# A chunked delta rule computed by columns instead of by rows, with its decayed products on GpSimd

### What is the reference?

```python
# 16 heads of 128, 64 tokens a core; q, k, v: projection, causal convolution of 4 taps, silu
a, beta, g = sigmoid(x @ Wa + ba), sigmoid(x @ Wb + bb), sigmoid(x @ Wg)
def step(S, t):                       # S: heads x v x k
    q_t, k_t, v_t, a_t, b_t = t       # k_t carries the factor 128 ** -0.5
    err = einsum('bhvk,bhk->bhv', S, k_t) - v_t
    S = a_t[..., None] * S - (b_t[..., None] * err)[..., None] * k_t[:, :, None, :]
    return S, einsum('bhvk,bhk->bhv', S, q_t)
o = scan(step)                        # a decays per v lane
x = x + (layernorm(o) * ln_g + ln_b) * g @ Wo
```

### What does the change do?

Inside a chunk the recurrence goes by columns. As soon as the coefficient of token r is known, its share in all later tokens of the chunk is added to their sums, for v and for o at once: one product (column r of the table e, 2 x 16 heads x (16 - l) numbers a lane, times the coefficient) and one addition, both with all operands in SBUF. There is no aging; instead column r of e is TensorE's row, copied to SBUF by ScalarE and multiplied by the decays between r and each later token by GpSimd (`decayed`), up to 16 tokens ahead. The decay products (the tables `d_first`, `d_last`) are made by GpSimd, for three chunks ahead of the recurrence and for the last one within chunk 1. The two gate units are projected within the first chunk; the a units come first and the v units last. The masked block products move from the recurrence's beginning into chunks 0 and 1. Two of the five groups of expert weights are loaded only after the recurrence, since the tables lie in their place.

```diff
-    UNITS = [(m, s) for m in "vkqag" for s in range(2)]
+    UNITS = [(m, s) for m in "akqvg" for s in range(2)]
     FIRST, RING = 4, 6
+    SLOTS = (0, 1, 2, 3, 4, 5, 0, 1, 4, 5)
+    D_LAST = 6144
...
+    OFF = [s * L - s * (s - 1) // 2 for s in range(L + 1)]
+    TRI = OFF[L]
+    HALF = 2 * L
...
-        v, a, gate = sb("v", [P, HH, T]), sb("a", [P, HH, T]), sb("gate", [P, HH, T])
+        vo = sb("v_and_o", [P, HH, 2, T + 1])
+        a, gate = sb("a", [P, HH, T]), sb("gate", [P, HH, T])
...
-        gh = sb("products", [P, HH, T])
+        gh = sb("products", [P, HH, 2, HALF])
...
+        def e_col(s):
+            return e_area[:, 2 * HH * OFF[s]:2 * HH * OFF[s + 1]].rearrange("p (h i t) -> p h i t", h=HH, i=2)
+
+        def d_cols(s):
+            return d_first[:, :, HH * OFF[s]:HH * OFF[s + 1]].rearrange("p n (h t) -> p n h t", h=HH)
+
+        def d_col(n, s):
+            return d_cols(s)[:, n] if n < NCH - 1 else d_last[:, HH * OFF[s]:HH * OFF[s + 1]].rearrange("p (h t) -> p h t", h=HH)
...
-                sp.wait_ge(lin_full, RING)
+                sp.wait_ge(lin_full, MAIN)
+                next_weights.begin(sp, (1,))
+                sp.wait_ge(lin_full, len(UNITS))
                 sp.dma_start(wo[:], ins["L1_attn_Wo"].rearrange("(h p) n -> p h n", p=P)).then_inc(wo_loaded, 16)
-
-                sp.wait_ge(lin_full, len(UNITS))
-                next_weights.begin(sp, range(3))
                 sp.wait_ge(linT_full, len(UNITS))
                 sp.wait_ge(zb_ready, N_BLOCKS)
-                next_weights.begin(sp, (3, 4))
+                next_weights.begin(sp, (0, 4))
+
+                sp.wait_ge(e_used, T)
+                next_weights.begin(sp, (2, 3))
...
-                        for i in range(2):
-                            last = nc.tensor.matmul(by_step[i * C:(i + 1) * C, h, :], kq[:, i, h, :], kq[:, 0, h, :], start=True, stop=True)
+                        last = nc.tensor.matmul(by_step[:, h], kq[:, 0, h, :], kq[:, :, h, :], start=True, stop=True)
...
-                def row(t):
-
-                    if t >= 3:
-                        pe.wait_ge(row_used, t - 2)
-                    for i in range(2):
-                        last = nc.tensor.matmul(row_ps[t % 3][:, i * HH * L:(i + 1) * HH * L].rearrange("p (h j) -> p h j", h=HH),
-                                                env.ident[:, i * C + t:i * C + t + 1].broadcast_to([P, P]), gh[:, :, of(t // L)], start=True, stop=True)
-                    last.then_inc(row_full, 1)
...
+                def row(r):
+
+                    n, l = divmod(r, L)
+                    if r >= 2:
+                        pe.wait_ge(e_in, r - 1)
+                    at = n % 2 * L
+                    nc.tensor.matmul(row_ps[r % 2][:, 0:2 * HH * (L - l)].rearrange("p (h i t) -> p h i t", h=HH, i=2),
+                                     env.ident[0:C, r:r + 1].broadcast_to([C, P]), gh[0:C, :, :, at + l:at + L], start=True, stop=True).then_inc(row_full, 1)
...
+                    if t + L < T:
+                        row(t + L)
+                    if n == 0 and l in GATE_AT:
+                        i = GATE_AT[l]
+                        pe.wait_ge(*((conv_used, len(CONV)) if i == 0 else (lin_ready, MAIN + 1)))
+                        project(GATE[i], linT_ps[0])
+                    if n == 0 and l in GATE_T_AT:
+                        i = GATE_T_AT[l]
+                        if i:
+                            pe.wait_ge(gate_used, i)
+                        transposes(GATE[i], linT_ps[1])
...
+                def row_copied(r):
+                    l = r % L
+                    act.wait_ge(row_full, r + 1)
+                    if r >= L:
+                        act.wait_ge(e_used, r - L + 1)
+                    nc.scalar.copy(e_col(l).rearrange("p h i t -> p (h i t)"), row_ps[r % 2][:, 0:2 * HH * (L - l)]).then_inc(e_in, 1)
...
+                    if t + L < T:
+                        row_copied(t + L)
+                    if n == 0 and l - 1 in GATE_AT:
+                        line_copied(GATE[GATE_AT[l - 1]], linT_ps[0])
+                    if n == 0 and l - 1 in GATE_T_AT:
+                        i = GATE_T_AT[l - 1]
+                        act.wait_ge(linT_full, GATE[i] + 1)
+                        hs = slice(i * 2 * HU, (i + 1) * 2 * HU)
+                        src = linT_ps[1].rearrange("p (j f t) -> p f j t", j=HU, f=2)
+                        nc.scalar.activation(gate[:, hs].rearrange("p (f j) t -> p f j t", f=2), src, ACT.Sigmoid).then_inc(gate_ready, 1)
+                        act.wait_ge(gate_ready, i + 1)
+                        act.sem_inc(gate_used, 1)
...
+                for s in range(L - 2, -1, -1):
+                    st(nc.gpsimd.tensor_tensor(cf[:, :, :, s], cf[:, :, :, s + 1], a_n[:, :, :, s + 1], ALU.mult))
+                pool.sem_inc(tails_ready, 1)
+
+                pool.wait_ge(lin_full, len(A) + 2)
+                for s in range(L):
+                    last = nc.gpsimd.memset(d_cols(s)[:, :, :, 0:1], 1.0)
+                st(last)
+                for s in range(L - 2, -1, -1):
+                    st(nc.gpsimd.tensor_tensor(d_cols(s)[:, :, :, 1:], d_cols(s + 1), repeat(a_n[:, 0:NCH - 1, :, s + 1:s + 2], 3, L - 1 - s), ALU.mult))
+
+                def whole_decay(n):
+
+                    nc.gpsimd.tensor_tensor(pa[:, :, of(n)], d_col(n, 0), repeat(a[:, :, n * L:n * L + 1], 2, L), ALU.mult).then_inc(pa_ready, 1)
...
+                def decayed(r):
+
+                    n, l = divmod(r, L)
+                    if l == L - 1:
+                        return
+                    pool.wait_ge(e_in, r + 1)
+                    e_ = e_col(l)[:, :, :, 1:]
+                    d_ = repeat(d_col(n, l).rearrange("p h (i t) -> p h i t", i=1)[:, :, :, 1:], 2, 2)
+                    nc.gpsimd.tensor_tensor(e_, e_, d_, ALU.mult).then_inc(e_ready, 1)
+
+                for r in range(L):
+                    decayed(r)
+                whole_decay(1)
+                whole_decay(2)
+                for t in range(T):
+                    n, l = divmod(t, L)
+                    if n and l == 1 and n < NCH - 1:
...
+                    for q_ in blocks_at(t):
+                        if q_ == 0:
+                            pool.wait_ge(zmask_ready, 1)
+                        pool.wait_ge(zb_in, q_ + 1)
+                        nc.gpsimd.tensor_tensor(zb[:, q_], zb[:, q_], zmask[:, (BLOCKS[q_ // NG][1] - 1) * NG + q_ % NG], ALU.mult).then_inc(zb_ready, 1)
+                    if t + L < T:
+                        decayed(t + L)
+                    if n == 1:
+                        s = L - 1 - l
+                        if l == 0:
+                            pool.wait_ge(lin_full, MAIN)
+                            for s in range(L):
+                                last = nc.gpsimd.memset(d_col(NCH - 1, s)[:, :, 0:1], 1.0)
+                            st(last)
+                        else:
+                            st(nc.gpsimd.tensor_tensor(d_col(NCH - 1, s)[:, :, 1:], d_col(NCH - 1, s + 1), repeat(a[:, :, (NCH - 1) * L + s + 1:(NCH - 1) * L + s + 2], 2, L - 1 - s),
+                                                       ALU.mult))
+                        if s == 0:
+                            whole_decay(NCH - 1)
...
-                def output_products(t):
-                    n, l = divmod(t, L)
-                    nc.vector.tensor_tensor(tmp2[:, :, 0:l + 1], cf[:, n, :, 0:l + 1], rows(t)[:, 1, :, 0:l + 1], ALU.mult).then_inc(row_used, 1)
-
-                def output_sum(t):
-                    dve.wait_ge(row_used, t + 1)
-                    return tick(nc.vector.tensor_reduce(o[:, :, t], tmp2[:, :, 0:t % L + 1], X, ALU.add))
-
-
-                for t in range(T):
-                    n, l = divmod(t, L)
-                    cc = cf[:, n]
-                    dve.wait_ge(row_full, t + 1)
-                    if l == 0:
-                        if n:
-                            dve.wait_ge(z_full, n)
-                            dve.wait_ge(pa_ready, 1)
-                            v_, chunk_pa = by_group(v[:, :, of(n)]), by_group(pa[:, :, of(n)])
-                            first = tick(nc.vector.tensor_tensor(v_[:, :, :, 0], v_[:, :, :, 0], z4[:, 0, :, :, 0], ALU.add))
-                            later = tick(nc.vector.tensor_tensor(by_group(tmp[:])[:, :, :, 1:], z4[:, 0, :, :, 1:], chunk_pa[:, :, :, 0:L - 1], ALU.mult))
-                            dve.wait_ge(scan, first)
-                            done = tick(nc.vector.tensor_copy(cc[:, :, 0], v[:, :, t]))
-                            nc.vector.tensor_tensor(by_group(ob[:]), z4[:, 1], chunk_pa, ALU.mult).then_inc(z_used, 1)
-                            dve.wait_ge(scan, later)
-                            later = tick(nc.vector.tensor_tensor(v[:, :, t + 1:t + L], v[:, :, t + 1:t + L], tmp[:, :, 1:], ALU.add))
-                        else:
```

(152 more changed lines are left out.)

296 lines of the change are left out of this document (125 added, 171 removed).

### What does the profiler show before the change?

How to read it: one execution, slowest core, us unless ns; L and a number is a source line. 1 busy time by engine, 2 the same in 40 slices (tenths; PEclk the granted TensorE clock), 3 DMA queues, 4 the chain that set the end, 5 groups by cost and what they waited for, 6 DMA issues and landing times. The chain is left out here.

```text
span 1419.1 us, 18540 instructions; the slowest of 8 cores (1401.4 to 1419.1 us)
## 1 busy us (share of the span) xinstructions
PE 1216.1 (86%) x6692; PEld 799.7 (56%) x6723; DVE 1006.2 (71%) x1957; ACT 462.4 (33%) x718; POOL 515.8 (36%) x457
## 2 busy tenths in 40 slices
PE   4899989999999979997999999755777776898857
PEld 3475675675766757555666666423555453366612
DVE  3587685686696986569676667857898993677831
ACT  2131231232222232222222222225687792631011
POOL 2344343343444534324343334226544541051200
PEclk9899999999999989998999999988999997998979
DMA  8788988979657546313899946477888887985000
GB/s 231 222 219 204 256 241 210 244 238 279 172 162 195 141 117 213 104 45 104 256 281 276 275 143 194 105 234 267 278 270 264 288 284 266 346 247 197 1 5 4
DMA packets 186282, 286.54 MB, mean 202 GB/s; under 512 B 16264, under 2 KB 117256, under 8 KB 186064
## 3 DMA queue, kind: packets, MB, share of 16 engines
q1 hardware_dynamic: 171648, 256.76, 61.4%
q10 hardware_dynamic: 14544, 28.59, 6.9%
HBM read 219.62 MB, written 65.71 MB: 201 GB/s over the span
## 5 line engine op out<-in xcount | busy, mean ns | idle before, releaser
L337 PE MATMUL banks<-kv_w_hi,kv_ctxT_hi 128*128 128x512 f32 x808 | 341.5, 423 | 25.7 <-POOL kv_ctxT_lo L403 17.2
L337 PE MATMUL banks<-kv_w_hi,kv_ctxT_lo 128*128 128x512 f32 x808 | 322.3, 399 | 0.0
L337 PE MATMUL banks<-kv_w_lo,kv_ctxT_hi 128*128 128x512 f32 x808 | 321.8, 398 | 0.0
L418 POOL TENSOR_TENSOR kv_kn<-kv_kn,kv_ks 128x512 f32<-128x512 f32 (+1 forms) x101 | 106.1, 1051 | 383.3 <-DVE kv_kn L467 383.3
L337 PEld LDWEIGHTS banks<-kv_w_hi,kv_ctxT_hi 128*128 128x128 f32 x808 | 155.7, 193 | 90.7 <-issue 62.7
L396 ACT CAST kv_k<-kv_r 128x512 bf16<-128x512 f32 (+1 forms) x101 | 62.1, 615 | 382.5 <-DVE kv_r L475 382.5
L403 POOL TENSOR_TENSOR kv_ctxT_lo<-kv_ctxT,kv_ctxT_hi 128x512 fp32r<-128x512 f32 (+1 forms) x101 | 132.0, 1307 | 147.0 <-ACT kv_ctxT_hi L373 147.0
L337 PEld LDWEIGHTS banks<-kv_w_hi,kv_ctxT_lo 128*128 128x128 f32 x808 | 155.1, 192 | 36.3
L337 PEld LDWEIGHTS banks<-kv_w_lo,kv_ctxT_hi 128*128 128x128 f32 x808 | 156.1, 193 | 28.8 <-issue 1.0
L1672 POOL TENSOR_TENSOR ca_values<-ca_values,ca_v_scale_inv 128x1088 f32<-128x1088 f32 (+1 forms) x48 | 118.9, 2482 | 113.4 <-DMA ca_values<-v_d 103.2
L459 DVE TENSOR_TENSOR kv_kn<-banks,kv_bias 128x512 f32<-128x512 f32 (+1 forms) x101 | 69.3, 686 | 105.7 <-PE banks L337 105.4
(11 more groups left out here) (398 smaller groups left out, 1905.8 us busy)
## 6 DMA issues: line engine op xcount, KB each, us to landing
kv_ctxT<-ctxT SPq DMA_DIRECT2D x50, 512.0 KB, 9.9
v_d<-kv_values SPq DMA_DIRECT2D x25, 1024.0 KB, 8.3
kA_d<-kv_k SPq DMA_DIRECT2D x50, 512.0 KB, 8.0
common<-ctxT SPq DMA_DIRECT2D x24, 1024.0 KB, 16.3
common<-ctx ACTq DMA_DIRECT2D x48, 512.0 KB
common<-kA_d SPq DMA_DIRECT2D x45, 512.0 KB, 6.1
ca_values<-v_d SPq DMA_DIRECT2D x40, 544.0 KB, 5.6
kB_d<-kv_k SPq DMA_DIRECT2D x25, 512.0 KB, 10.1
```

The source lines that it names most:

```text
L337: last = self.env.nc.tensor.matmul(bank, a[:, c, :], b[:, c, f], start=c == 0 and m == 0, stop=c == ND - 1 and m == 2)
L418: nc.gpsimd.tensor_tensor(heads, heads, repeat(self.ks[j % 2][0:n, 0, :].rearrange("p (h a) -> p h a", a=1), 2, HD), ALU.mult).then_inc(se ...
```

### How fast was the old version?

| what | value |
|---|---|
| time, median of 3 runs | 1428.73 us (1418.80 to 1433.49) |
| profiled execution: time, span of its slowest core | 1420.82 us, 1419.1 us |
| busy over the span | PE 1216.1, DVE 1006.2, POOL 515.8, ACT 462.4 us |
| delta rule's stage begins, its recurrence begins | at 1195.3, at 1254.7 us |
| recurrence ends, next stage begins | at 1353.2, at 1374.1 us |
| 1280 to 1300 us: busy DVE, PE, POOL, ACT | 15.94, 19.04, 3.88, 2.66 us |
| 1320 to 1340 us: busy DVE, PE, POOL, ACT | 17.67, 17.02, 2.02, 1.59 us |
| DMA share, 1280 to 1300 us and 1320 to 1340 us | 0.91, 0.00 |

### Faster or slower?

Run time went up by 3.2%.

| | before | after |
|---|---|---|
| time, median | 1423.76 us (4 runs) | 1476.47 us (4 runs) |
| ratio | | 1.0317, 95% interval 1.0190 to 1.0444 |
| profiled execution: span of its slowest core | 1419.1 us | 1465.7 us |
| delta rule's stage, median and range of the 8 cores | 178.0 us (177.9 to 178.8) | 217.1 us (216.3 to 217.4) |
| from the stage's start to the recurrence, core 4 | 59.3 us | 66.1 us |

The kernel is slower by 3.2%. Two of its four runs, 1481.5 and 1531.0 us, fell into a slower state that some executions of any of these kernels show, so the ratio rests on the other two, 1467.4 and 1471.4 us. The stage is counted from its first VectorE operation (the layer norm's statistics) to the same operation of the next stage; within one execution it varies by 1 us between the cores, while the start of the stage varies by 17 us before and 26 us after.

A forecast was written before the change was run, and what follows sets the result against it. VectorE's chain was taken to bound the recurrence: 83 us for three chunks, 10 for chunk starts, 24 for the last chunk, 117 in all, 19 more. With a start 2 to 3 us later, 21 more: 1450 us, range 1412 to 1474.

The forecast's parts named there:

- the recurrence's 117 us: Forecast length of the recurrence: 83 us for three chunks, 10 for chunk starts, 24 for the last chunk; 19 more than before.
- VectorE's chain bounds this stretch: In the recurrence, 98.5 us before the change, VectorE's operations were said to set the time, with everything behind waiting for its end.
- the fixed chain: At the starts of three chunks in the recurrence: some 3.5 us each, 10 us in the sum.
- VectorE and GpSimd exclude each other: In three chunks nearly each of 96 VectorE operations waits 0.6 us for GpSimd before its own 0.26 us: 83 us.
- The undisturbed columns: The recurrence's 128 VectorE operations, if nothing holds them up: 55 us, plus about 5 us between dependent ones.
- The 24 us that the sum had for the last chunk: The recurrence's last chunk, expected to be less disturbed by GpSimd than the other three: 24 us.
- The start: Ahead of the recurrence: gate units gone, v convolutions last, first column through copy and product; start 2 to 3 us later.
- The tail: After the recurrence: the expert weights loaded at its end have 21 us in which to arrive.

### Why was the prediction right in direction and wrong in the price of its steps?

- **Main cause.** The stage of the delta rule got 39 us longer, and the largest part, 15 to 18 us, is TensorE at half its clock. The change cut the row matmuls' contraction from 128 to 64 lanes. In the recurrence TensorE then stayed at a granted clock of 0.50 while busy for 15.93 of 16.00 us; before, it had 0.99. With the contraction put back to 128 lanes, 64 of them zeros, and nothing else changed, the clock came back within the first rows, and the stage took 202.5 instead of 217.1 us. With the gate units also ahead of the recurrence it took 198.8, against 216.3 with the gate units ahead and the rows left at 64 lanes.
- **The direction and the time.** The forecast was slower, 1450 us in a range of 1412 to 1474. The two runs behind the ratio took 1467.4 and 1471.4 us, inside the range; the median of all four, 1476.47 us, is 2.5 us above it. The kernel got slower by 3.2%, about twice the 1.5% of the forecast. The direction came out for a reason that I had only in part, and two errors hid part of each other: of the recurrence's 117 us, 107 were columns and 10 chunk starts, and measured were 91.4 and 39.1.
- **"VectorE's chain bounds this stretch."** This is the step that failed. It came near before the change, where VectorE waited 9.8 us for TensorE within the recurrence. After it, VectorE stood still for 35.4 us at the starts of three chunks, waiting for TensorE, of which I had priced nothing but the fixed chain: some 3.5 us for each chunk start, 10 in the sum, where 39.1 were measured. I never added up TensorE's work: 16 rows ahead, 16 more in the chunk, nine block products and two gate units, in one queue.
- **VectorE and GpSimd exclude each other.** The mechanism was right and its value on the path was not. An addition of 0.29 us took 0.98 and ended 0.14 us after the GpSimd operation beside it. The columns of the first three chunks took 75.3 us in all, 27 more than three times the undisturbed last one; I had expected 83. With memsets that read nothing in place of GpSimd's 60 decayed products (37.9 us of work instead of 51.4) the columns fell by 16 us, but the stage by 4.0: what VectorE gained in chunk 0 it then waited for TensorE. With the rows over 128 lanes and the gate units gone from the chunk the same edit gave 6.1 us, and TensorE was still waited for. By the Trainium skill, "SBUF — State Buffer", section "Who interferes with whom", a VectorE instruction with two SBUF inputs contends with a GpSimd instruction that reads SBUF, and not with one that only writes it; this case agrees, since the write-only memsets brought chunk 0's columns from 25.5 to 16.6 us, and with neither products nor memsets they took 17.1.
- **The undisturbed columns.** I had 55 us for VectorE's operations and 5 between them, 15 for a chunk. The last chunk took 16.1 us. That term held. The 24 us that the sum had for the last chunk did not: I had expected GpSimd to disturb it too, and GpSimd had hardly anything left to do in it.
- **The start.** I put the recurrence 2 to 3 us later, for the v units' convolutions, which come last, and the first column's way; it came 6.7 us later on core 4 (66.1 instead of 59.3 us after the stage's start). The gate units' absence gained nothing: TensorE stood idle for 8.46 us ahead of the first row, waiting for VectorE, and putting them back ahead left the start where it was (66.4 us). VectorE had become the limit there, with convolution additions beside GpSimd's decay tables (0.856 us on average in place of 0.676) and the masks, 4.5 us, moved to it. Which of these cost how much was not tried.
- **The tail.** That the expert weights loaded last would arrive in time was right: from the recurrence's end to the next stage passed 20.2 us, before 21.0.
- **The clock.** I took full clock for granted, since the rows before had 0.99; over 64 lanes they had 0.50. The Trainium skill, "TensorE: Matmul & The Clock Gate", section "What's actually happening", says that the array's default is the lower level and that activity releases it. If being busy were enough, the clock should have risen with the 64-lane rows; the trace differs, 0.50 in stretches that were 10.00 of 10.00 us busy, and here the measurement decides. The 128-lane rows, which came back to 1.00 after the same idle time, are what the rule describes.
- **What stays open.** With the rows over 128 lanes, the gate units ahead and memsets for the decayed products, all three together, the stage is still 14.7 us above that of the kernel before: 8 of them lie ahead of the recurrence, 7 inside it (105.2 against 98.4 us). Inside it VectorE still waits: 22.5 us at the chunk starts for TensorE and 9.7 us within the columns for the layer norm's standard deviation, while TensorE waits 13.5 us in its queue for GpSimd's squares of the layer norm (core 4). That these waits are the 7 us is argued, no run takes them away. In the kernel with the rows over 64 lanes, leaving the decayed products out altogether gave 6.8 us more than making them write-only, so a part is GpSimd's time.

### What carries over to other kernels?

When work is taken off the bounding engine, add up every other queue over the same stretch, chunk by chunk: a lane cut or a unit moved "off the path" can make the next engine the limit, and then the cost that was foreseen disappears behind it. A matmul over half the contraction lanes was not cheaper here; look at the granted clock after such an edit, and if it has fallen, try zeros in the unused lanes. Taking 16 us of exclusion out of VectorE's operations was worth 4, since VectorE then waited anyway; only runs that change one cause in the presence and the absence of the other show it.

### What was not expected of the hardware?

- Rows that contract over 64 lanes, with a few block products over 128 between them, did not bring TensorE's clock back from 0.50 in 26 us of uninterrupted work. In a run with 3.7 us of idle time in the 5 us before them, the clock, 0.90 in that 10 us stretch, went to 0.50 as they began and stayed there for 40 us and more. The same columns over 128 lanes, after 8.4 us of idle time, had it back at 1.00 by the end of the first 16 rows.
- At full clock a 64-lane row takes about the time of a 128-lane one: two of 384 and 352 columns took 1.50 us over 64 lanes and 1.40 over 128.
- The busy share hid this: TensorE was busy for 85% of the span after and 86% before.
